# Ranks' one-hots in 32 small instructions, and the fourth gather buffer moved to the last twelve heads of a trip

**Trace summary.** The page is one execution under the profiler, slowest core; times in us unless marked ns, Lnnn a source line. Parts: engine busy times, 40 slices in busy tenths (PEclk is TensorE's granted clock), DMA queues, the critical chain, the costliest instruction groups (busy, mean ns, idle before and its releaser), DMA issues. The chain is left out here.

```text
span 14836.1 us, 252831 instructions
## 1 busy us (share of the span) xinstructions
PE 11361.4 (77%) x64936; PEld 9591.2 (65%) x64936; DVE 9237.2 (62%) x47438; ACT 8207.2 (55%) x25283; POOL 10688.9 (72%) x11093
## 2 busy tenths in 40 slices
PE   6777777788778778877877877878777787887544
PEld 5666666666666666666666666666666676666433
DVE  4666666666666666666666666666666666666551
ACT  2555565555555555555555555555555555555432
POOL 1777777777777777777777777777777777777774
PEclk6665666666666656666666666665666666666555
DMA  1222222222222222222222222222222222222221
GB/s 41 77 73 80 80 74 80 78 76 76 79 80 74 79 78 74 80 80 73 78 79 76 76 79 80 74 79 78 74 80 80 73 79 78 76 77 80 77 76 45
DMA packets 599408, 1122.95 MB, mean 76 GB/s; under 512 B 279137, under 2 KB 284595, under 8 KB 597654
## 3 DMA queue, kind: packets, MB, share of 16 engines
q0 software_dynamic: 354816, 727.37, 18.7%
q1 hardware_dynamic: 242966, 377.42, 8.0%
HBM read 1042.37 MB, written 63.72 MB: 75 GB/s over the span
## 5 line engine op out<-in xcount | busy, mean ns | idle before, releaser
L1110 POOL DMA_INDIRECT G<-in_table,rows_at x11088 | 10688.6, 964 | 3978.7 <-issue 3345.3
L1030 ACT ACTIVATE GW<-G,weight 128x128 f32<-128x128 f32 x11088 | 3650.4, 491 | 516.1 <-DMA G<-in_table,rows_at 379.5
L1486 DVE SCALAR_TENSOR_TENSOR E<-ps_d,E 128x256 f32<-128x256 f32 x1584 | 666.8, 421 | 2332.7 <-ACT E L1010 2330.6
L759 PE MATMUL ps_a<-T,E 128*128 128x128 f32 x6336 | 1645.3, 407 | 231.3 <-DVE E L1486 230.3
L1503 DVE TENSOR_REDUCE kv_sum<-GW 128x128 f32<-128x2048 f32 x693 | 1575.9, 2274 | 343.1 <-ACT GW L1030 343.1
L759 PEld LDWEIGHTS ps_a<-T,E 128*128 128x128 f32 x6336 | 1328.7, 292 | 483.7 <-issue 470.2
L772 PE MATMUL ps_d<-sr,c_pick 128*128 128x128 bf16 x9504 | 1322.1, 286 | 15.4 <-ACT sims L994 15.4
L923 ACT ACTIVATE P_hid<-ps,nb,rq 99x99 f32<-99x99 f32 (+1 forms) x2048 | 948.6, 476 | 679.3 <-DVE nb L1230 679.3
L772 PEld LDWEIGHTS ps_d<-sr,c_pick 128*128 128x128 bf16 x9504 | 1066.1, 135 | 129.7 <-issue 62.5
L1446 DVE SCALAR_TENSOR_TENSOR sims<-cell_no,placef,pair_rows 128x50 f32<-128x50 f32 x5544 | 1120.4, 266 | 1.7
L607 PE MATMUL ps<-v,PT 99*99 99x64 f32 x6144 | 866.3, 301 | 225.8 <-DVE O L1239 221.1
(11 more groups left out here) (228 smaller groups left out, 23141.7 us busy)
## 6 DMA issues: line engine op xcount, KB each, us to landing
T<-dense_rows SPq DMA_DIRECT2D x792, 256.0 KB
G<-in_table,rows_at POOLq DMA_INDIRECT x11088
kv_rows<-kv_sum SPq DMA_DIRECT2D x99, 512.0 KB
r_kv<-kv_rows SPq DMA_DIRECT2D x64, 792.0 KB
pix<-in_pixT SPq DMA_DIRECT2D x66, 594.0 KB, 4.5
xb<-xn_rows SPq DMA_DIRECT2D x99, 32.0 KB
r_h<-h_rows SPq DMA_DIRECT2D x64, 49.5 KB
r_x<-xn_rows SPq DMA_DIRECT2D x64, 49.5 KB
```

The lines of the kernel that those rows point to most:

```text
L759: mm = nc.tensor.matmul(ps_a[:, h * 2 * D:(h + 1) * 2 * D], E[(n - 2) % 3][:, a * TILE:(a + 1) * TILE], T[at2 // GROUP % RING][:, at2 % GR ...
L1030: ins = nc.scalar.activation(scaled_rows[:, :, j], rows[:, j * 2 * D:(j + 1) * 2 * D], ACT.Copy, scale=weight[b][:, g, j:j + 1])
L1110: pool.indirect_dma_start(G[SLOT[b * NG + g]][:, j * 128:(j + 1) * 128], None, c["table"], bass.IndirectOffsetOnAxis(ap=rows_at[b][:, g * ...
```

**Old kernel.**

| what | before |
|---|---|
| median of 3 runs | 14845.91 us (14834.05 to 14850.54) |
| the profiled execution, its own time | 14837.93 us |
| its span | 14836.1 us |
| PE / PEld busy | 11361.4 us (77%) / 9591.2 us (65%) |
| DVE busy | 9237.2 us (62%) |
| ACT busy | 8207.2 us (55%) |
| POOL busy | 10688.9 us (72%) |

**Reference program.**

```python
# per token and head: 64 similarities to each of two key halves, the 16 best of each
sim = jnp.einsum('pbnhd,pkhd->pbnhk', q, pk_keys)
scores, idx = jax.lax.top_k(sim, PK_TOPK)                 # PK_TOPK = 16
index = (idx0[..., :, None] + idx1[..., None, :])         # idx1 = idx[1] * NUM_KEYS
score = (scores[0][..., :, None] + scores[1][..., None, :])
final_scores, pk_idx = jax.lax.top_k(score, FINAL_TOPK)   # the 16 best pairs
final_indices = jnp.take_along_axis(index, pk_idx, axis=-1)
final_scores = jax.nn.softmax(final_scores, axis=-1)
k = jnp.einsum('bnhk,bnhkd->bnhd', kv_scores, keys_table[ind])
v = jnp.einsum('bnhk,bnhkd->bnhd', kv_scores, values_table[ind])
```

**Patch.** The two one-hot instructions of 2048 elements per partition (compare, then multiply) and the copy into cut_at are replaced by 32 tensor_scalar instructions of 64 elements, each with two per-partition numbers (compare with the first, multiply by the second), issued in two pieces of 16. The layout of rank_of puts the rank outermost, so that what a matmul reads is contiguous. The lists SLOT and BACK are turned: the fourth buffer serves heads 9 to 20 of a trip instead of heads 0 to 11.

```diff
-SLOT = ((0, 1, 2, 3) * 3 + (0, 1, 2) * 3)
-BACK = ((3,) * 3 + (4,) * 12 + (3,) * 6)
+SLOT = ((0, 1, 2) * 3 + (0, 1, 2, 3) * 3)
+BACK = ((4,) * 3 + (3,) * 9 + (4,) * 9)
...
-        rank_of = sims[:].bitcast(BF16)[:, 0:ND * TOPK * 2 * NK].rearrange("p (n k r) -> p n k r", n=2 * ND, k=NK)
+        rank_of = sims[:].bitcast(BF16)[:, 0:ND * TOPK * 2 * NK].rearrange("p (r n k) -> p r n k", r=TOPK, n=2 * ND)
...
-        keys_k = sb("keys_k", [TILE, NK, TOPK], BF16)
-        idx_at = sb("idx_at", [TILE, ND, 2, TOPK], BF16)
+        keys = sb("keys", [TILE, NK], BF16)
+        idx_at = sb("idx_at", [TILE, ND, 2, TOPK])
...
-                        mm = nc.tensor.matmul(ps_d[1][:, 3 * TILE:4 * TILE], rank_of[:, :, :, r].rearrange("p a k -> p (a k)"), ident_b[:], start=(r == 0), stop=(r == TOPK - 1))
+                        mm = nc.tensor.matmul(ps_d[1][:, 3 * TILE:4 * TILE], rank_of[:, r, :, :].rearrange("p a k -> p (a k)"), ident_b[:], start=(r == 0), stop=(r == TOPK - 1))
...
-                    own.step(nc.vector.tensor_copy(cut_at[:, :, 0, :], cuts[:]))
                     yield
-                    own.step(nc.vector.tensor_tensor(rank_of, keys_k[:].unsqueeze(1).to_broadcast([TILE, 2 * ND, NK, TOPK]),
-                                                     idx_at[:].rearrange("p h a k -> p (h a) k").unsqueeze(2).to_broadcast([TILE, 2 * ND, NK, TOPK]), ALU.is_equal))
-                    yield
-                    own.wait()
-                    nc.vector.tensor_tensor(rank_of, rank_of, cut_at[:].rearrange("p h a k -> p (h a) k").unsqueeze(2).to_broadcast([TILE, 2 * ND, NK, TOPK]), ALU.mult).then_inc(rank_ready, 1)
-                    yield
+                    for half_of in range(2):
+                        for r in range(half_of * TOPK // 2, (half_of + 1) * TOPK // 2):
+                            for h in range(ND):
+                                for a, value in ((0, cuts[:, h, r:r + 1]), (1, float(TOPK - r))):
+                                    ins = nc.vector.tensor_scalar(rank_of[:, r, 2 * h + a, :], keys[:], idx_at[:, h, a, r:r + 1], value, ALU.is_equal, ALU.mult)
+                        if half_of:
+                            ins.then_inc(rank_ready, 1)
+                        yield
```

More of the change, by code:

```diff
@@ L81 @@
 A_ACT_STEPS = 14
-FRONT_STEPS = 224
+FRONT_STEPS = 222
 FRONT_REST = 5
@@ L316, in tower @@
         pick = sb("c_pick", [2 * NK, CHUNKS * TILE], BF16)
[L317 to L320, removed]
+        whole = pairs[:].rearrange("p h c -> p (h c)")[:, 0:ND * 2 * NK]
+        shifted_sim = whole.rearrange("p (h a k) -> p h a k", h=ND, a=2)
+        rest = pairs2[:].rearrange("p h c -> p (h c)")[:, 0:ND * 2 * NK]
+        thirds = sb("shifted_thirds", [TILE, 3, ND * 2 * NK], BF16)
+        sr = sb("sr", [2 * NK, ND * 4 * TILE], BF16)
         E = [sb(f"E{e}", [TILE, 2 * TILE]) for e in range(3)]
@@ L324, in tower @@
         ps_a = ctx.enter_context(nc.psum_tensor("ps_a", [128, 512], F32))
-        keys_k = sb("keys_k", [TILE, NK, TOPK], BF16)
-        idx_at = sb("idx_at", [TILE, ND, 2, TOPK], BF16)
+        keys = sb("keys", [TILE, NK], BF16)
+        idx_at = sb("idx_at", [TILE, ND, 2, TOPK])
         cuts = sb("cuts", [TILE, ND, TOPK])
-        cut_at = sb("cut_at", [TILE, ND, 2, TOPK], BF16)
         RU = HV // 4
@@ L379, in tower @@
         bstep = sem("b_vector_step")
-        SETUP = 46
+        SETUP = 45
         consts_in, setup = sem("a_consts_in"), sem("a_setup")
@@ L1142, in _ @@
                             at += n
-                nc.vector.tensor_copy(keys_k[:, 0:NC, :], iota[:].unsqueeze(2).to_broadcast([TILE, NC, TOPK])).then_inc(setup, 1)
-                nc.vector.tensor_scalar(keys_k[:, NC:NK, :], iota[:, 2 * NC - NK:NC].unsqueeze(2).to_broadcast([TILE, NK - NC, TOPK]), float(NK - NC), None, ALU.add).then_inc(setup, 1)
+                nc.vector.tensor_copy(keys[:, 0:NC], iota[:]).then_inc(setup, 1)
+                nc.vector.tensor_scalar(keys[:, NC:NK], iota[:, 2 * NC - NK:NC], float(NK - NC), None, ALU.add).then_inc(setup, 1)
                 nc.vector.tensor_copy(pick[0:NK, :].rearrange("p (a c) -> p a c", a=NK), bcast(k["ident"][0:NK, 0:NK], 1, [NK, NK, NK])).then_inc(setup, 1)
                 nc.vector.tensor_copy(pick[NK:2 * NK, :].rearrange("p (a c) -> p a c", a=NK), bcast(k["ident"][NK:2 * NK, NK:2 * NK], 2, [NK, NK, NK])).then_inc(setup, 1)
-                for r in range(TOPK):
-                    last = nc.vector.memset(cut_at[:, :, 1, r:r + 1], float(TOPK - r))
-                last.then_inc(setup, 1)
                 nc.vector.memset(eps_ln[:], LN_EPS).then_inc(setup, 1)
@@ L1380, in front @@
                     own.wait()
-                    whole = shifted_sim[:].rearrange("p h a k -> p (h a k)")
                     own.link(nc.vector.tensor_copy(thirds[:, 0, :], whole))
-                    own.link(nc.vector.tensor_tensor(rest[:], whole, thirds[:, 0, :], ALU.subtract))
-                    own.link(nc.vector.tensor_copy(thirds[:, 1, :], rest[:]))
-                    nc.vector.tensor_tensor(thirds[:, 2, :], rest[:], thirds[:, 1, :], ALU.subtract).then_inc(stage_ready, 1)
+                    own.link(nc.vector.tensor_tensor(rest, whole, thirds[:, 0, :], ALU.subtract))
+                    own.link(nc.vector.tensor_copy(thirds[:, 1, :], rest))
+                    nc.vector.tensor_tensor(thirds[:, 2, :], rest, thirds[:, 1, :], ALU.subtract).then_inc(stage_ready, 1)
                     yield
```

**After the run.** New time over old: 1.0089, so slower.

| what | before | after |
|---|---|---|
| median | 14839.98 us (4 runs, 14828.87 to 14850.54) | 14967.49 us (4 runs, 14962.58 to 14987.75) |
| ratio after / before | | 1.0089, 95% interval 1.0071 to 1.0106 |
| the profiled execution, time and span | 14837.93 / 14836.1 us | 14963.69 / 14961.9 us |
| DVE busy | 9237.2 us | 9558.9 us |
| POOL busy | 10688.9 us | 10593.6 us |

The kernel is slower by 0.9%, about 128 us.

The account below looks back on a forecast made before the run. GpSimd's floor was put at 14034 us, limiting only the last two trips, not the steady ones. 14846 + 5 (lists) + 30 (VectorE) - 10 (gathers) gave about 14870 us; predicted 14865 us, range 14790 to 14950.

Parts of the forecast that it names:

- GpSimd isn't the limit in the steady trips, so its stalls are worth nothing there: Steady trips: GpSimd waits 59.0 us from 1500 to 4000 us; removing stalls of about 10 us a trip gains nothing.
- The lists come to about +5 us: up to 16 us lost early, 10 us won at the end: Turned SLOT and BACK: three buffers filled first cost early trips; GpSimd enters the last two further ahead; net near +5 us.
- 32 small instructions cost 4.2 us, +1.6 us a tile: VectorE's one-hots: 32 at MAX8's 0.13 us replace about 2.6 us a tile; 150 us of work over 93 steady tiles.
- A fifth of the added time is on the path, since VectorE idles much of the time: VectorE in 93 steady tiles: of 150 us of added work a fifth lengthens the kernel, +30 us.
- Without the large one-hots GpSimd saves 1.5 us a tile, real only in the last six tiles, 10 us: GpSimd's gathers, 1.98 us beside a large one-hot against 0.94, get shorter; counts in six POOL-bound tiles, -10 us.
- The way named for a clear loss: VectorE's small instructions at 0.2 us, 6.4 us a tile, a third of the added 3.8 us paid: +115 us, 14960 us.

**Why the prediction was wrong.**

The forecast was 14865 us, within a range up to 14950; 14967 us came. The cause is the added VectorE time of the one-hots: 32 small VectorE instructions take 5.8 us a tile where two large ones and a copy took 2.6. Of the 322 us that this adds, 128 us (40%) came out in the kernel's time. With the old buffer lists and only the small instructions the kernel took 178 us more than before; with only the lists turned, 11 us more. With 16 small instructions instead of 32 the loss was gone (-17 us), and with each of the 32 issued twice it was 529 us. In the steady trips the loss shows in TensorE's account as the same matmuls taking longer at a lower granted clock, and not as longer waits.

- **GpSimd isn't the limit in the steady trips, so its stalls are worth nothing there.** Right: ScalarE is not seen waiting for rows from 1500 to 13000 us before or after, and turning the lists alone gave no gain. That the turned lists would remove these stalls, about 10 us a trip, was wrong: from 1500 to 4000 us GpSimd waited 59.0 us for a free buffer before and 64.2 us with only the lists turned, in 39 pieces instead of 15.
- **The lists come to about +5 us: up to 16 us lost early, 10 us won at the end.** Near: +11 us measured, within its uncertainty of nothing. By the trace with only the lists turned, 14 us were lost by tile 4, where with three buffers filled ahead ScalarE waited 66.5 us for rows in the first 1500 us instead of 48.0, and the last five tiles were 8 us shorter.
- **32 small instructions cost 4.2 us, +1.6 us a tile.** This is the first step that failed. The price was taken from MAX8, 0.13 us from one to the next on 64 elements. A tensor_scalar with one number from memory took 0.15 us and with two 0.20 us, mean 0.18: +3.2 us a tile, double. The Trainium skill, in "Perfetto Trace Analysis", section "Optimizing Scalar/DVE Operations", gives an overhead of about 60 ns for each VectorE instruction on SBUF (the core's on-chip memory) and says that larger operations can improve throughput if the engine is saturated. With that figure and the 0.59 ns an element of the large instruction (1.21 us for 2048), 64 elements would take about 0.10 us, an estimate; the direction agrees, and the measured 0.15 and 0.20 us decide.
- **A fifth of the added time is on the path, since VectorE idles much of the time.** The second step that failed. The steady trips lost 1.5 us a tile of 3.2 us added, 47%. With the measured price alone this term would have been 60 us and the forecast about 14900 us, inside the range, so both steps had to fail. A fixed share is also the wrong form. VectorE waits for ScalarE to write E, the dense head's exponentials, and work fills that wait first: two more large instructions a tile in the kernel before (213 us) took 180 us out of it and cost 22 us. Beyond that the wait gave almost nothing more up to 339 us of added work (2151, 2141 and 2131 us in three kernels; with 880 us added it was 1910), and each further microsecond cost 0.6 us or more: a third large instruction, 126 us more of VectorE, took the loss from 22 to 206 us. The sum is not all, though: the same 32 small instructions in four pieces instead of two cost 116 us, not 178.
- **Without the large one-hots GpSimd saves 1.5 us a tile, real only in the last six tiles, 10 us.** Near: all gathers together took 95 us less, 1.0 us a tile, and with the small instructions alone the last five tiles were 10 us shorter. With the lists turned too they were 17 us shorter.
- **The way named for a clear loss**, 0.2 us an instruction and a third of the excess on the path, 14960 us, came nearest: 0.18 us and 47% were measured. It stood just outside of the range, and slower by over 0.2% had a chance of only 0.36.

Not foreseen at all was the clock. TensorE's granted clock was 0.617 to 0.624 in the runs of the kernel before and 0.607 to 0.610 after the change, and the same matmuls took 122 us more of its busy time, of 126 us that the span grew. Over 60 steady tiles TensorE's idle time stayed (1772 us before, 1777 after), and 31.8% of its matmuls began at 2.4 GHz instead of 34.3%. A kernel with five large one-hot instructions a tile in place of the two shows the low clock too (0.601 to 0.607), so it isn't tied to the small instructions. Within the 32 small instructions alone, where nothing but the run differs, 0.612 went with 14947 us and 0.606 with 15002 us, and over the 19 runs of the kernel before a fitted line has 6.4 us for each 0.001. By that line a fall of 0.013 is worth about 80 us, an estimate from runs that merely go together, while TensorE's account alone would put the whole loss of the steady trips there. Which came first isn't shown: the clock may fall and lengthen the tile, or VectorE may lengthen the tile and TensorE's slower matmuls fill it. Past the 32 the clock isn't needed: with each of the 32 issued twice it stayed at 0.607, 351 us were added, and TensorE's idle time over the same 60 tiles rose from 1762 to 1994 us. Why the clock falls with some 245 us and more of added VectorE time, while it stays at 0.619 with 213 us in two large instructions, stays open, as does the 78 us between 28 small instructions and two large ones with two large copies at nearly the same VectorE time.

**What to carry to other kernels.**

Price a small instruction by the distance between the starts of instructions of its own kind, with its own number of operands from memory, times their count. Before calling added work on a half-idle engine cheap, find the wait that it will fill and how much this wait can give up for each round of the loop: here about 2 us a tile were nearly free, and past them most was paid. Then split the span of the same rounds into TensorE's busy and idle time: this tells whether a loss is waiting or slower matmuls. A stall of an engine for which nobody waits isn't worth a buffer.

**What the runs showed of the hardware.**

- A tensor_scalar of 128 x 64 in bf16 followed the last one after 0.15 us with one per-partition number from memory and after 0.20 us with two. A tensor_tensor of 2048 elements took 1.21 us in one instruction.
- A gather on GpSimd that began beside a large VectorE compare or multiply could last longer: one that began 0.05 us after the start of a multiply took 1.98 us instead of 0.94, and the 335 gathers that overlapped one anywhere in the kernel before took 1.27 us in the mean. Beside the small instructions at 7017 to 7020 us the gathers kept to 0.94 and 0.95 us, as in this timeline of GpSimd after the change:
```profile
7017.24 0.94 POOL L1110 DMA_INDIRECT G<-in_table,rows_at  x1 [0.30 <-issue]
7018.49 0.95 POOL L1110 DMA_INDIRECT G<-in_table,rows_at  x1 [0.30 <-issue]
7019.74 0.94 POOL L1110 DMA_INDIRECT G<-in_table,rows_at  x1 [0.30 <-issue]
```
  The Trainium skill, "SBUF — State Buffer", section "Who interferes with whom", says that a VectorE instruction with two inputs in SBUF contends with a GpSimd instruction that reads SBUF, and infers that a tensor_tensor doesn't hold up the making of DMA descriptors. The gather reads its row numbers, rows_at, from SBUF, and it was twice as long beside one, which agrees with the first. Which part of the gather was held up, the trace doesn't show, so the second isn't borne out here: the gather as a whole was delayed.
- TensorE's mean granted clock was 2% lower in the kernels with 322 to 339 us more work on VectorE in two pieces a tile: matmuls of one line (ps_d from sr) took 286 ns in the mean before and 289 after, those of the dense sum 407 and 412. At either level of the clock the matmuls of tiles 30 to 90 took what they did before (264 and 265 ns at 2.4 GHz, 399 and 398 at 1.2 GHz); fewer of them began at 2.4 GHz.
